# Edge lists of groups 16 to 103 made by GpSimd and ScalarE instead of VectorE

## The diff under test

For groups 16 to 103 GpSimd makes the bases, starts, places, offsets, rows and placed numbers, in 32-bit whole numbers and in lists of their own. It runs thirteen operations, 12 of them over 128x352 elements: three of them and a small one can begin as soon as the destinations have come, and the other nine wait for the source's block, which VectorE still makes with a shift at group 8. ScalarE copies three finished lists to 16 bits, after its evictions of groups 9, 12 and 14, and waits there for GpSimd. VectorE keeps the shift, the next group's node and block (128x87 elements each) and the second row. The lists of groups 0 to 15 are made as before.

```diff
+HALVED = (9, 12, 14)
@@ lists
-        src_i, dst_i, type_i, block_i, first_i, start_i, offset_i, aft_i = (
-            lists[:, block, WIDTH // 2 - TILES:WIDTH // 2] for block in range(8))
+        (src_i, dst_i, type_i, block_i, first_i, start_i, offset_i, aft_i, from_i, row_i, placed_i,
+         lead_i) = (lists[:, block, WIDTH // 2 - TILES:WIDTH // 2] for block in range(12))
@@ GpSimd
+            pool.wait_ge(constants, 16)
+            pool.wait_ge(dst_in[1], 32)
+            pool.wait_ge(base_ready, 1)
+            nc.gpsimd.tensor_scalar(base_i[:, some], by_tile(first_i)[:, some, 0], 0, LAST_BASE,
+                                    ALU.max, ALU.min).then_inc(base_ready, 1)
+            pool.wait_ge(base_ready, 2)
+            nc.gpsimd.tensor_tensor(of(start_i), of(first_i), bases, ALU.subtract
+                                    ).then_inc(whole_step, 1)
+            nc.gpsimd.tensor_tensor(of(from_i), of(dst_i), bases, ALU.subtract
+                                    ).then_inc(whole_step, 1)
+            pool.wait_ge(whole_step, 1)
+            pool.wait_ge(place_ready, 1)
+            nc.gpsimd.tensor_scalar(place_i[:, span], of(start_i), 0, MOST_SHIFT,
+                                    ALU.max, ALU.min).then_inc(place_ready, 1)
+            pool.wait_ge(block_found, 1)
+            nc.gpsimd.tensor_scalar(of(aft_i), of(block_i), HALVES[1].start, None, ALU.is_ge
+                                    ).then_inc(whole_step, 1)
+            nc.gpsimd.tensor_scalar(of(row_i), of(block_i), P, None, ALU.mult
+                                    ).then_inc(whole_step, 1)
+            pool.wait_ge(whole_step, 4)
+            nc.gpsimd.tensor_tensor(of(row_i), of(src_i), of(row_i), ALU.subtract
+                                    ).then_inc(whole_step, 1)
+            pool.wait_ge(place_ready, 2)
+            nc.gpsimd.tensor_tensor(of(offset_i), of(from_i), place_i[:, span], ALU.subtract
+                                    ).then_inc(whole_step, 1)
+            pool.wait_ge(whole_step, 6)
+            nc.gpsimd.tensor_scalar(of(placed_i), of(offset_i), FORE, None, ALU.mult
+                                    ).then_inc(whole_step, 1)
+            nc.gpsimd.tensor_scalar(of(lead_i), of(offset_i), -FORE * (TILE_W - 1), None, ALU.add
+                                    ).then_inc(whole_step, 1)
+            pool.wait_ge(whole_step, 7)
+            nc.gpsimd.tensor_tensor(of(placed_i), of(placed_i), of(block_i), ALU.add
+                                    ).then_inc(whole_step, 1)
+            pool.wait_ge(whole_step, 8)
+            nc.gpsimd.tensor_tensor(of(lead_i), of(lead_i), of(aft_i), ALU.mult
+                                    ).then_inc(whole_step, 1)
+            pool.wait_ge(whole_step, 10)
+            nc.gpsimd.tensor_tensor(of(placed_i), of(placed_i), of(lead_i), ALU.subtract
+                                    ).then_inc(whole_step, 1)
@@ ScalarE
+            def halve(step):
+                span = slice(FIRST, GROUPS)
+                pairs = slice(FIRST * PAIRS, GROUPS * PAIRS)
+                act.wait_ge(whole_step, (2, 5, 11)[step])
+                if step == 1:
+                    nc.scalar.copy(edge_row[:, pairs, 1, :],
+                                   row_i.rearrange("p (h t) -> p h t", t=PAIR)[:, pairs]
+                                   ).then_inc(halved, 1)
+                else:
+                    to, made = ((edge[:, FROM_BASE, :], from_i), (edge[:, PLACED, :], placed_i)
+                                )[step // 2]
+                    nc.scalar.copy(by_tile(to)[:, span], by_tile(made)[:, span]
+                                   ).then_inc(halved, 1)
...
+                if group in HALVED:
+                    halve(HALVED.index(group))
@@ VectorE, before the compares of group 16
-                    dve.wait_ge(prep, ready_made(1)["moved"])
+                    dve.wait_ge(halved, 3)
+                    dve.wait_ge(prep, 1 + STEPS + 3)
                     dve.wait_ge(type_step, 4)
@@ VectorE, between the compares
                 if group == 8:
-                    dve.wait_ge(dst_in[1], 32)
-                    find_base(1, other_span)
-                if group == 9:
-                    dve.wait_ge(base_ready, 2)
-                    find_start(1, other_span)
-                    find_from_base(1, other_span)
-                elif group == 10:
-                    find_place(1, other_span)
-                    find_next_node(1, other_span)
+                    dve.wait_ge(src_in[1], 16)
+                    nc.vector.tensor_scalar(
+                        by_tile(block_i)[:, other_span], by_tile(src_i)[:, other_span],
+                        P.bit_length() - 1, None, ALU.arith_shift_right
+                        ).then_inc(block_found, 1)
                 elif group == 11:
-                    find_block(1, other_span)
-                    find_aft(1, other_span)
+                    find_next_node(other_span)
                 elif group == 12:
-                    find_offset(1, other_span)
+                    find_next_block(other_span)
                 elif group == 13:
-                    find_row(1, other_span)
-                elif group == 14:
-                    find_placed(1, other_span)
-                    find_lead(1, other_span)
-                    find_next_block(1, other_span)
-                elif group == 15:
-                    find_second_row(1, other_span)
-                    find_moved(1, other_span)
+                    find_second_row(other_span)
```

More of the change, by code:

```diff
@@ L381, in gnn_program @@
         place_ready = sem("place_ready")
+        whole_step = sem("whole_step")
+        block_found = sem("block_found")
+        halved = sem("halved")
         x_hi = sem("x_hi")
@@ L834, in _, with of @@
             nc.gpsimd.memset(marks[:, REL_ROW:P], 1.0).then_inc(constants, 1)
+            span = slice(FIRST, GROUPS)
+            some = slice(FIRST + 1, GROUPS)
+            def of(listed):
+                return by_tile(listed)[:, span]
+            bases = base_i[:, span].unsqueeze(2).to_broadcast([P, GROUPS - FIRST, GROUP])
+            pool.wait_ge(constants, 16)
[3 more added lines that the diff above has]
+                                    ALU.max, ALU.min).then_inc(base_ready, 1)
@@ L1282, in inner, with find_base, find_start, find_from_base @@
                 return slice(span.start, min(span.stop, early))
-            def ready_made(part):
-                return {name: 1 + STEPS * part + k + 1 for k, name in enumerate(
+            STEPS = 12
+            MADE = {name: k + 2 for k, name in enumerate(
                     ("start", "from_base", "next_node", "block", "aft", "offset", "row", "placed",
                      "lead", "next_block", "second_row", "moved"))}
-            STEPS = 12
-            def find_base(part, span):
-                some = slice(span.start + part, min(span.stop + 1, GROUPS))
+            def find_base(span):
+                some = slice(span.start, min(span.stop + 1, GROUPS))
                 nc.vector.tensor_scalar(base_i[:, some], by_tile(first_i)[:, some, 0], 0, LAST_BASE,
                                         ALU.max, ALU.min).then_inc(base_ready, 1)
-            def find_start(part, span):
+            def find_start(span):
                 nc.vector.tensor_tensor(by_tile(start_i)[:, span], by_tile(first_i)[:, span],
                                         of_groups(span), ALU.subtract).then_inc(prep, 1)
-            def find_from_base(part, span):
+            def find_from_base(span):
                 nc.vector.tensor_tensor(by_tile(edge[:, FROM_BASE, :])[:, span],
@@ L1306, in find_from_base, with find_place, find_next_node @@
                                         ).then_inc(prep, 1)
-            def find_place(part, span):
-                dve.wait_ge(prep, ready_made(part)["start"])
+            def find_place(span):
+                dve.wait_ge(prep, MADE["start"])
                 nc.vector.tensor_scalar(place_i[:, span], by_tile(start_i)[:, span], 0,
                                         MOST_SHIFT, ALU.max, ALU.min).then_inc(place_ready, 1)
-            def find_next_node(part, span):
+            def find_next_node(span):
                 some = inner(span)
+                if span.start:
+                    dve.wait_ge(base_ready, 2)
                 nc.vector.tensor_tensor(next_node[:, some], by_tile(dst_i)[:, some, GROUP - 1],
@@ L1317, in find_next_node, with find_block @@
                                         ).then_inc(prep, 1)
-            def find_block(part, span):
-                dve.wait_ge(src_in[part], 16)
+            def find_block(span):
+                dve.wait_ge(src_in[0], 16)
                 nc.vector.tensor_scalar(by_tile(block_i)[:, span], by_tile(src_i)[:, span],
@@ L1323, in find_block, with find_aft, find_offset @@
                                         ).then_inc(prep, 1)
-            def find_aft(part, span):
```

(55 more changed lines are left out.)

## The computation

```python
edge_index = jnp.stack([src, dst])
# layer 0
msg = (x[src] + rel_emb[types]) @ W_msg.T + b_msg
x1 = layernorm(x + x @ W_self.T + b_self + segment_sum(msg, dst) / max(deg, 1))
# layers 1 and 2, with agg(h) = segment_sum(h[src], dst) / max(deg, 1)
h = swish(agg(x1) @ W1_l.T + b1 + x1 @ W1_r.T)
out = layernorm(x1 + agg(h) @ W2_l.T + b2 + h @ W2_r.T)
```

## Baseline

| | |
|---|---|
| median of 3 runs | 327.61 us (327.53 to 327.79) |
| the profiled execution | 328.19 us, its span 326.3 us |
| TensorE matmuls busy | 314.8 us, 96% of the span |
| VectorE busy | 230.4 us, 71% |
| ScalarE busy | 166.8 us, 51% |
| GpSimd busy | 5.0 us, 2%, all before 5.9 us |
| granted TensorE clock | 0.994 of full speed |

### Profiler output for the unedited kernel

How to read it: one execution, slowest core, us unless ns; L and a number is a source line. 1 busy time by engine, 2 the same in 40 slices (tenths; PEclk the granted TensorE clock), 3 DMA queues, 4 the chain that set the end, 5 groups by cost and what they waited for, 6 DMA issues and landing times.

```text
span 326.3 us, 10255 instructions
## 1 busy us (share of the span) xinstructions
PE 314.8 (96%) x3878; PEld 241.9 (74%) x3878; DVE 230.4 (71%) x588; ACT 166.8 (51%) x370; POOL 5.0 (2%) x20
## 2 busy tenths in 40 slices
PE   4999899999999999999999999999999999999993
PEld 2999899999999999999964554554564555545672
DVE  7999999999999999998687844403408236235254
ACT  2878577889788798798622331221232401201211
POOL 6000000000000000000000000000000000000000
PEclk9999999999999999999999999999999999999997
DMA  6300000000000000000021111111011112221111
GB/s 218 115 3 2 2 2 12 2 4 10 3 4 9 3 5 7 6 7 3 21 53 21 25 26 28 27 21 28 10 24 24 26 45 43 52 52 35 26 46 38
DMA packets 22087, 8.88 MB, mean 27 GB/s; under 512 B 16671, under 2 KB 21652, under 8 KB 22036
## 3 DMA queue, kind: packets, MB, share of 16 engines
q1 hardware_dynamic: 21748, 8.10, 10.2%
q10 hardware_dynamic: 288, 0.07, 0.1%
HBM read 3.02 MB, written 1.60 MB: 14 GB/s over the span
## 4 chain that ended last, share of the span: by engine, by line
PE 86%; DVE 10%; issue 0%; ACT 0%; DVEq 0%
PE ps L1117 40%; PE ps L1095 20%; PE ps L1015 16%; PE ps L1190 4%; PE ps L1171 4%; DVE hot L1436 3%; DVE hot L1428 2%; PE ps L1022 2%; DVE table L1446 1%; PE ps L1032 1%; PE ps L1052 0%; DVE window_hot L1418 0%; DVE next_hot L1413 0%; DVE stats L1547 0%; PE ps L1131 0%
## 5 line engine op out<-in xcount | busy, mean ns | idle before, releaser
L1117 PE MATMUL ps<-counts,table 128*128 128x512 f16 (+3 forms) x785 | 134.0, 329 | 0.0
L953 ACT CAST counts<-ps 128x494 f32 x208 | 107.4, 574 | 25.1 <-PE ps L1015 24.1
L1117 PEld LDWEIGHTS ps<-counts,table 128*128 128x128 f16 x785 | 63.9, 97 | 65.1 <-issue 0.4
L1015 PE MATMUL ps<-hot 128*128 128x143 f16 (+1 forms) x832 | 86.7, 226 | 1.5 <-DVE hot L1436 1.0
L1095 PE MATMUL ps<-table,counts 128*128 128x128 f16 x1200 | 81.9, 218 | 0.0
L1015 PEld LDWEIGHTS ps<-hot 128*128 128x128 f16 x832 | 69.1, 98 | 3.8 <-DVE hot L1436 2.0
L1436 DVE TENSOR_TENSOR hot<-iota,edges 128x1100 f16<-128x1100 f16 x104 | 71.1, 725 | 0.0
L1095 PEld LDWEIGHTS ps<-table,counts 128*128 128x128 f16 x1200 | 67.8, 97 | 0.0
L1022 PE MATMUL ps<-window_hot,hot 128*128 128x19 f16 x416 | 57.2, 181 | 0.0
L1428 DVE TENSOR_TENSOR hot<-iota,edge_rows 128x1536 f16<-128x1536 f16 (+1 forms) x53 | 49.8, 940 | 3.0 <-PE ps L1052 2.3
L1022 PEld LDWEIGHTS ps<-window_hot,hot 128*128 128x128 f16 x416 | 39.8, 98 | 0.1
(11 more groups left out here) (133 smaller groups left out, 216.0 us busy)
## 6 DMA issues: line engine op xcount, KB each, us to landing
edge_rows<-table SPq DMA_TRANSPOSE x54, 2.3
table<-x_turned SPq DMA_DIRECT2D x1, 832.0 KB, 7.4
out<-new_first SPq DMA_DIRECT2D x3, 256.0 KB, 2.6
table<-x_turned SPq DMA_DIRECT2D x1, 512.0 KB, 4.7
out<-hot SPq DMA_DIRECT2D x2, 256.0 KB
window_hot<-table SPq DMA_TRANSPOSE x23, 2.4
iota<-table SPq DMA_TRANSPOSE x21, 2.3
counts<-counts SPq DMA_DIRECT2D x6, 53.0 KB
```

The lines of the kernel that those rows point to most:

```text
L953: nc.scalar.copy(A[:, HALVES[half], bass.ds(bases[group % 8], GROUP_W)], window(group, half).rearrange("p w b -> p b w")).then_inc(copied[ ...
L1015: return nc.tensor.matmul(window(group, half)[:, at[t], :], row(tiles[t], LOW_AT, P), blocks_of(tiles[t], half), start=group == half == t ...
L1117: last = nc.tensor.matmul(ps[:, sums_bank(q), 0:nodes], table[:, b, which, :], A[:, b, at:at + nodes], start=b == which == 0, stop=b + 1 = ...
```

## A guess before measuring

VectorE was taken to bound the kernel up to group 16 and TensorE after it; 327.6 - 1.0 (wait collected) + about 4 (exclusion or late chain) = 330.6 us, range 326.5 to 334.0.

## Timing with the edit

The edit cost 0.84% of the run time.

The kernel with the change takes 330.54 us (330.28 to 330.69, 4 runs) against 327.67 us before in the same comparison: 2.87 us slower, ratio 1.0084 (95% interval 1.0071 to 1.0096). The profiled execution took 330.69 us with a span of 328.5 us. TensorE is still 96% busy, VectorE's busy time is unchanged (230.7 us after 230.4), although it runs ten operations less, and GpSimd's has grown from 5.0 to 22.0 us.

The account below looks back on a forecast made before the run.

Parts of the forecast that it names:

- VectorE paces the kernel up to group 16: Up to group 16 VectorE never idles and sets the pace; TensorE waits 1.05 us for group 16's one-hots.
- what TensorE loses by then stays in the total: After group 16 TensorE is the limit to the end, so its gain or loss by then stays.
- the two engines exclude each other: GpSimd operations reading SBUF and VectorE's compares of two SBUF inputs block each other before group 16; partial exclusion weighed in.
- the 7 to 12 us that full exclusion was to cost: Time of GpSimd's thirteen operations before group 16, all lost by VectorE if the engines fully exclude each other.
- the 3 to 8 us left of them after the saving: TensorE's lateness at group 16 if VectorE loses 7 to 12 us and saves 3.8.
- the upper sum: By the skill's exclusive-lock rule, VectorE loses 7 to 12 us, saves 3.8; TensorE 3 to 8 us later at group 16.
- GpSimd's operations cost 0.55 to 0.99 us each: Bounds for one 128x352 operation, priced by the element from GpSimd's memset and select; 7 to 12 us in all.
- the exclusion costs TensorE about 4 us: Term of the sum for lateness at group 16: about 4 us added to the total.
- the 3.8 us saved: Ten operations taken from VectorE, most 0.43 to 0.44 us from start to start, some 3.8 us together.
- another way to some 3 us: GpSimd's nine operations after the shift end late and hold ScalarE at group 14: about 3 us.
- TensorE collects the 1.05 us it had waited before group 16: TensorE's wait for group 16's one-hots goes: 1.0 us off the total, the most TensorE can gain.
- ScalarE's copies cost their 0.5 to 0.6 us: Three copies on ScalarE of 0.5 to 0.6 us, at places where its evictions already come back to back.

## Afterwards

### Why the prediction was right, and where its sum was not

The change made the kernel 2.87 us slower (330.54 against 327.67 us). The main cause: the last of the lists of groups 16 to 103 is ready too late. It hangs on nine dependent GpSimd operations, which lasted from 23.58 to 36.83 us, 13.3 us, where by their undisturbed lengths (four of 1.10 us and five of 0.80 to 0.93 us) they need 8.4 to 9 us. Most of the rest is exclusion: operations of GpSimd that read SBUF and operations of VectorE with two inputs in SBUF hold each other up. ScalarE's copy then ended at 37.36 us, VectorE started on group 16 at 37.38 and TensorE at 39.44 us, where it had started at 36.62.

This is one of two gates, and each is late by itself. The other is the place of the copies on ScalarE, behind its evictions: in the profile of the change ScalarE came free only 0.39 us before GpSimd's last list was ready. With the copy of the rows moved one group ahead, so that VectorE hardly waited for it, the end of the chain alone still made group 16 3.70 us late. With the nine operations over 4 columns instead of 352, and the copies where the change has them, group 16 was 1.84 us late instead of 3.11. With the nine operations over 4 columns and the copies one group sooner, it came 0.60 us early and the kernel was as fast as before (327.14 against 327.74 us).

Step by step:

- That VectorE paces the kernel up to group 16, and that what TensorE loses by then stays in the total: right. TensorE was 3.1 us late at group 16, 3.1 at group 20, and the whole 2.9.
- That the two engines exclude each other: right in kind, and partial, as the sum had weighed it. With thirteen operations of the same kinds run beside the old kernel, for nobody, VectorE's operations grew by 5.4 us in all and the kernel took 5.5 us more. VectorE saved nothing in that run, so this stands against the 7 to 12 us that full exclusion was to cost, not against the 3 to 8 us left of them after the saving, and it lies below. The Trainium skill (SBUF — State Buffer, "SBUF: two separate sides") calls the shared pair of ports an exclusive lock, taken for the whole instruction by whichever of a GpSimd operation and such a VectorE operation starts first. The trace agrees in part: a compare of 128x304 grew from 0.31 to 0.90 us there, but an operation of GpSimd of 2.20 us made the compares beside it only 0.27 us longer, and the upper sum that the prediction took from this rule did not come.
- That GpSimd's operations cost 0.55 to 0.99 us each: a little low. Undisturbed they took 0.80 to 0.93 us with two inputs and 1.10 us with one and a constant, and (beside VectorE's compares in every run) 2.20 us with two steps in one, some 12.8 us for all thirteen where 7 to 12 were expected. The Trainium skill (GPSIMD Engine Reference, "Elementwise — side-by-side cycle accounting") has about 2.6 cycles an element for two inputs at 1.2 GHz; an estimate from that for 352 is 0.76 us, and the 0.80 us agree.
- That the exclusion costs TensorE about 4 us by making VectorE later: mis-sized, and in the wrong place. In the change VectorE's operations grew by 1.1 us before group 8 and by 2.9 us after it, against the 3.8 us saved, so its own work came out nearly even. What made it late were two waits for ScalarE's copies, 1.81 us for the rows and 1.34 us for the places. The second the prediction had named as another way to some 3 us, GpSimd's chain ending late and holding ScalarE at group 14; the first it had not.
- That TensorE collects the 1.05 us it had waited before group 16: failed. It waited 1.59 us at group 14, 0.22 at group 15 and 0.33 at group 16 instead. The sum took this gain and a later VectorE together, and the gain needs a VectorE that is sooner.
- That ScalarE's copies cost their 0.5 to 0.6 us: their length was right (0.49 to 0.52 us), but it isn't their price. Nor did the evictions come back to back at all three places: after those of group 12 ScalarE had been idle for 0.55 us in the kernel before, and still the copy of the rows put there was the one that VectorE waited 1.81 us for. VectorE ran two groups ahead of TensorE, and a copy that stands behind ScalarE's eviction of a group ties VectorE to TensorE's finish of that group. The rows were ready at 29.93 us and copied by 31.82. With the nine operations over 4 columns and the copies where the change has them, the kernel was 1.7 us slower, and ScalarE never waited for GpSimd there; with the copies one group ahead (after 11 and 13 instead of 12 and 14) it was level with before. This step was missing from the prediction.

The two gates don't add up: the copies' places alone made group 16 1.84 us late, the chain's end alone 3.70, and both with the change 3.11. The first four of GpSimd's operations (bases, starts, offsets from the base, places) made group 8 0.6 to 0.9 us late in these runs, but that was made up again where both gates were open. The size was foreseen at 330.6 us and came out at 330.54. That exclusion and a late chain make the kernel slower was foreseen and shown; the nearness is luck, since a term of 4 us stood for a smaller loss, a gain of 1 us didn't come and a term was missing.

What stays open: why the chain ended 26.04 us behind group 1 with the change and 28.46 us with the first four operations back on VectorE is read from one trace each, and which engine goes first at each meeting is not known. The nine operations at full size with both copies one group sooner were not run, nor was a chain that starts some groups earlier.

### What to carry to other kernels

Work moved from a full VectorE to GpSimd isn't all done beside it if both read SBUF. Count its time twice: once as length added to VectorE (here 5.4 us for some 12.8 us of GpSimd's operations), and once as delay of GpSimd's own chain, for which the undisturbed lengths are only a lower bound (here 13.3 us for some 8.4 to 9). A hand-over through an engine that works in a fixed order costs what that engine waits for ahead of it, not its own length; put it where the receiver's lead over the rest is kept. Look for the first place where the receiver waits after the change, and then for the next one behind it: removing the wait of 1.81 us only moved it to the next list.

### What the runs showed of the hardware

- A GpSimd operation that reads SBUF can be held up for long while VectorE issues back to back: 7.19 us for one of 1.10 us, with a single one-input operation of 0.33 us among VectorE's work in that time that didn't let it in. It isn't always so: the same operation took 3.40 us in the change and another of its kind 1.10 us in the run beside the old kernel, with VectorE no less busy. In the other order, two compares that take 1.37 us together grew to 2.82 us.
- The hold is shorter than the operation: one of GpSimd with one input, 2.20 us long, made the compares beside it 0.27 us longer. VectorE's operations with one input were held too, one of 128x352 whole numbers for 0.61 us instead of 0.33.
- Iotas of GpSimd, which write SBUF and read none, left the same compares at 0.95 and 1.36 us.
- A whole-number operation with one input and a constant takes GpSimd longer (1.10 us for 352 elements) than one with two inputs (0.80 to 0.93 us).
- In the run with the rows copied sooner, once TensorE had waited 3.73 us its granted clock was at 0.50 for a few microseconds more, and it lost 1.7 us more against the kernel before in that time. With the change itself the clock also fell, to 0.50 between 38 and 40 us, and sixteen products took 1.87 us instead of 1.05; they still ended 0.33 us before VectorE's one-hots of group 16 came, and TensorE's lateness stayed at 3.1 us behind it.
